# A bonus kept on feature rows, one output projection, biases on four tiles, and the last decay moved to the chunk's sum

## The edit

The bonus is summed by a product with r_k spread over all 64 features, so that it stands on feature rows, and is multiplied with values on feature rows, which ScalarE moves out of PSUM. head_sum and head_gate add it to the normed head and gate the sum; one projection of it serves the second norm, and gated_biases uses the same tile for the result. gated_biases runs as matmuls of 64x64 in two steps, with the gates transposed at full width so that they lie on both halves of the partitions. The keys are transposed for the state without the last decay; new_state applies it to the chunk's sum. The key factor and the half-and-half of the decay move from VectorE to ScalarE. The order of all engines and the places of the fill matmuls (keep_warm) are new.

```diff
 # GpSimd
-            def sum_outputs(q): ...
-            def written_hat(q): ...
-            def key_hat(q): ...
 # TensorE
             def project_vb(q):
-                for c in range(NCH):
-                    for a, b in CROSS:
-                        last = mm(bank(q, a)[dup[b], c * D:(c + 1) * D], Q[q].xm[dup[a], M_V, chunk_b(c, b)], sq[dup[a], W_V, :],
-                                  start=True, stop=True)
+                for a in range(2):
+                    last = mm(filled(bank(q, 0)[dup[a], :]), sq[dup[a], W_V, :], filled(Q[q].xm[dup[a], M_V, :]), start=True, stop=True)
-            def chunk_bonus(q):
+            def bonus_rows(q):
-                for c in range(NCH):
-                    for a, b in CROSS:
-                        last = mm(bank(q, 2 + a)[dup[b], c:c + 1], Q[q].rk[dup[a], chunk_b(c, b)], rk_col[dup[a], a:a + 1], start=True, stop=True)
+                for a in range(2):
+                    last = mm(bank(q, 2)[dup[a], :], rk_col[dup[a], 0:1].broadcast_to([D, D]), Q[q].rk[dup[a], :], start=True, stop=True)
             def hat(q, k):
-                turn(q, 3, (Q[q].bh, Q[q].kh)[k], "hats_turned")
+                turn(q, 3, (Q[q].bt, Q[q].kt)[k], "hats_turned")
-            def turn_bonus(q): ...
             def residual_rows(q):
                 centred(q, 0, Q[q].hT, centre, True, False)
-                centred(q, 0, Q[q].ogb, w_vo[:, 1, :], False, False)
             def gates(q):
-                    last = nc.tensor.transpose(bank(q, 2)[0:2 * EXPERTS, chunk(c)], Q[q].gate[:, 2 * c:2 * c + 2, :].rearrange("p a e -> p (a e)"),
-                                               eye[:])
+                    last = nc.tensor.transpose(bank(q, 2)[:, chunk(c)], Q[q].gate_twice[:, 2 * c * EXPERTS:2 * c * EXPERTS + P], eye[:])
-            def gated_biases(q):
...
+            def gated_biases(q, step):
+                if step == 0:
+                    pe.wait_ge(S[q]["act_done"], nth(q, "act_done"))
+                    pe.wait_ge(S[q]["gates_ready"], nth(q, "gates_ready"))
+                else:
+                    pe.wait_ge(S[q]["crossed"], nth(q, "crossed"))
+                for i in range(2):
+                    b = i if step else 1 - i
+                    for w, src, j in ((w_o, Q[q].ogT, i), (b_down, Q[q].gates_fm, 1 - i)):
+                        last = mm(bank(q, b)[dup[j], 0:NCH * HALF].rearrange("p (c t) -> p c t", c=NCH), w[dup[i]], fm(src)[dup[i], :, b, :],
+                                  start=step == 0, stop=False, skip_group_check=True)
+                if step == 0:
+                    last.then_inc(S[q]["crossed"], 1)
 # ScalarE
+            def key_factor(q):
+                activation(Q[q].t1, Q[q].aT[:], ACT.Identity, scale=half(K_A), bias=half_rest[:, K_A:K_A + 1]).then_inc(S[q]["k_factor"], 1)
+            def decay_sum(q):
+                activation(filled(Q[q].sig_w), filled(Q[q].sig_w), ACT.Identity, scale=0.5, bias=half_one[:]).then_inc(S[q]["sig_ready"], 1)
+            def projected_vb(q):
+                copy(filled(Q[q].bv[:]), filled(bank(q, 0))).then_inc(S[q]["vb_act"], 1)
 # VectorE
             def decay_scan(q):
-                ts(filled(t.sig_w), filled(t.sig_w), 0.5, 0.5, ALU.mult, ALU.add).then_inc(S[q]["sig_ready"], 1)
-            def key_factor(q): ...
             def new_keys(q):
-                stt(Q[q].k2[:], Q[q].t1, 1.0, Q[q].kT[:], ALU.add, ALU.mult).then_inc(S[q]["k2_ready"], 1)
+                tt(filled(Q[q].k2[:]), filled(Q[q].t1), filled(bank(q, 3)), ALU.mult).then_inc(S[q]["k2_ready"], 1)
-            def move_bonus(q): ...
             def head_bonus(q):
-                tt(rows(Q[q].bv[:]), tokens_of(q, 0), Q[q].bonus.rearrange("p (c a) -> p a c", a=2).unsqueeze(3).broadcast_to([P, 2, NCH, D]), ALU.mult).then_inc(S[q]["bv_ready"], 1)
+                tt(Q[q].bv[:], Q[q].bv[:], bank(q, 2), ALU.mult).then_inc(S[q]["bv_ready"], 1)
             def new_state(q, c):
                 if c == 0:
-                    nc.vector.tensor_copy(t.state[:], new).then_inc(S[q]["st_ready"], 1)
+                    tt(t.state[:], new, wide(t.e_incl[:, 0:2, CHUNK - 1]), ALU.mult).then_inc(S[q]["st_ready"], 1)
                 else:
-                    tt(t.state[:], t.state_d[:], new, ALU.add).then_inc(S[q]["st_ready"], 1)
+                    for b in range(2):
+                        stt(t.state[:, b, :], new[:, b, :], t.e_incl[:, 2 * c + b, CHUNK - 1:CHUNK], t.state_d[:, b, :], ALU.mult, ALU.add).then_inc(
+                            S[q]["st_ready"], 1)
-            def gate_bonus(q): ...
+            def head_sum(q):
+                stt(Q[q].ogT, bank(q, 2), v(GN_W), Q[q].bv[:], ALU.mult, ALU.add).then_inc(S[q]["og_part"], 1)
             def head_gate(q):
-                stt(Q[q].ogT, bank(q, 2), v(GN_W), Q[q].gT[:], ALU.mult, ALU.mult).then_inc(S[q]["og_ready"], 1)
+                stt(Q[q].ogT, Q[q].ogT, v(GN_B), Q[q].gT[:], ALU.add, ALU.mult).then_inc(S[q]["og_ready"], 1)
 # the order on VectorE up to quad 0's masks: before, then after
-  ... decay_scan(0) key_norms(0) key_factor(0) reading_down(0) token_steps(1) spread_inverse_norms(0) new_keys(0) mix(1, M_K)
-  removal_keys(0) removal_down(0) written_keys(0) keys_up(0) move_bonus(0) written_up(0) head_bonus(0) mix(1, M_R) mask(0, 0)
+  ... key_norms(0) decay_scan(0) token_steps(1) mix(1, M_K) mix(1, M_R) mix(1, M_G) spread_inverse_norms(0) new_keys(0) reading_down(0)
+  removal_keys(0) written_keys(0) removal_down(0) written_up(0) keys_up(0) key_norms(1) mix(1, M_V) head_bonus(0) mask(0, 0)
 # the end of the order on TensorE: before, then after
-  up(1, 7) down(1, 5) down(0, 7) down(1, 6) gated_biases(1) down(1, 7) gather(0, 0) gather(0, 1) gather(1, 0) gather(1, 1)
+  gated_biases(0, 1) gather(0, 0) up(1, 6) down(1, 5) up(1, 7) down(1, 6) gather(0, 1) gated_biases(1, 0) down(1, 7)
+  gated_biases(1, 1) gather(1, 0) gather(1, 1)
```

More of the change, by code:

```diff
@@ L110, in packed @@
     c["turned"] = np.concatenate([twice(w["attn_W_v"].T), twice(w["attn_W_o"].T), twice(w["attn_A_a"].T)], 1)
-    c["w_o"] = diagonal(w["attn_W_o"])
+    c["w_o"] = twice(w["attn_W_o"])
     c["w_g1"] = twice(w["attn_A_g"])
     c["w_g2"] = w["attn_B_g"]
-    c["rk_col"] = diagonal(w["attn_r_k"][:, None])
+    c["rk_col"] = twice(w["attn_r_k"][:, None])
     c["w_router"] = diagonal(w["ffn_Wr"])
@@ L160, in audio_tower @@
         masks = part(rest, REST, "masks", 3 + LEVELS)
-        w_router, router_b, rank, b_up = (part(rest, REST, n) for n in ("w_router", "router_b", "rank", "b_up"))
+        b_down, w_router, router_b, rank, b_up = (part(rest, REST, n) for n in ("b_down", "w_router", "router_b", "rank", "b_up"))
         w_down = part(rest, REST, "w_down", EXPERTS)
@@ L225, in tiles @@
             t.staged = own("staged_hats", 2 * COLS)
-            t.bh, t.kh = (t.staged[:, k * COLS:(k + 1) * COLS] for k in range(2))
-            t.ogT, t.xnT = t.bh, t.kh
-            t.bonus = own("bonus", GROUPS)
+            t.ogT, t.xnT = (t.staged[:, k * COLS:(k + 1) * COLS] for k in range(2))
             t.NA = own("NA", 2, NCH, 2, HALF)
@@ L306, in zero_padding @@
                 t = Q[q]
-                for tile in (t.delta, t.hT, t.sig_w, t.kk2, t.kT, t.aT, t.rT, t.gT, t.xm[:, M_V, :]):
+                for tile in (t.delta, t.k2, t.bv, t.hT, t.sig_w, t.kk2, t.kT, t.aT, t.rT, t.gT, t.xm[:, M_V, :]):
                     nc.gpsimd.memset(padding(tile[:]), 0.0)
@@ L840, in _ @@
             project_vb(0)
-            chunk_bonus(0)
-            project_early(1)
+            norms(1)
+            bonus_rows(0)
+            project_r(1)
             scores(0, 0)
             scores(0, 1)
-            project_r(1)
+            project_v(1)
             scores_n(0)
-            project_late(1)
+            project_g(1)
             level_y(0, 0)
             x_first(0)
-            norms(1)
+            turn_inverse_norms(1)
             level_z(0, 0)
-            project_v(1)
+            project_g2(1)
             level_y(0, 1)
+            level_t(0, 0)
             hat(0, 0)
-            level_t(0, 0)
-            project_g(1)
+            project_vb(1)
             level_z(0, 1)
-            turn_inverse_norms(1)
+            bonus_rows(1)
+            level_y(0, 2)
             hat(0, 1)
             level_t(0, 1)
-            level_y(0, 2)
-            project_g2(1)
+            scores(1, 0)
             level_z(0, 2)
-            project_vb(1)
-            chunk_bonus(1)
+            scores(1, 1)
             level_y(0, 3)
             level_t(0, 2)
-            scores(1, 0)
             level_z(0, 3)
-            scores(1, 1)
+            scores_n(1)
             level_y(0, 4)
             level_t(0, 3)
-            scores_n(1)
+            x_first(1)
+            level_y(1, 0)
+            level_z(0, 4)
             chunk_r(0, 0)
-            level_z(0, 4)
-            x_first(1)
+            level_z(1, 0)
             chunk_sa(0, 0)
-            level_y(1, 0)
+            hat(1, 0)
             chunk_state(0, 0)
```

(171 more changed lines are left out.)

216 lines of the change are left out of this document (86 added, 130 removed).

## The computation

```python
k = k * (1.0 + (a - 1.0) * k_a);  decay = jnp.exp(w)
def step(S, inp):                       # over the tokens
    sa = jnp.einsum('bvk,bk->bv', S, -kk_t)
    S = S * dec_t[:, None, :] + sa[:, :, None] * (kk_t * a_t)[:, None, :] + v_t[:, :, None] * k_t[:, None, :]
    return S, jnp.einsum('bvk,bk->bv', S, r_t)
o = (o - mu) * jax.lax.rsqrt(var + EPS) * gn_w + gn_b
o = o + jnp.sum(r * k * r_k, axis=-1, keepdims=True) * v       # the bonus
h = h + o * g @ W_o
...
for e in range(8):                      # on the normalised h
    y = y + (gelu(xn @ W1[e] + b1[e]) @ W2[e] + b2[e]) * w_full[..., e, None]
h = h + y
```

## Baseline

| | |
|---|---|
| time, median of 3 runs | 143.86 us (143.18 to 144.35) |
| profiled execution, its own time | 143.44 us |
| span in that profile, slowest core (core 0) | 141.7 us |
| TensorE matmul busy | 121.2 us (86%) |
| VectorE busy | 75.4 us (53%) |
| ScalarE busy | 63.6 us (45%) |
| GpSimd busy | 44.7 us (32%) |
| chain that ended last | TensorE 71%, VectorE 13%, ScalarE 4%, DMA 4% |

### One profiled run, no edit

One profiled execution on the slowest core, in us unless ns is written; L12 is line 12 of the kernel. 1 busy time (PEld: TensorE's weight loads), 2 busy tenths in 40 slices (PEclk: granted clock), 3 DMA queues, 4 the chain that ended last, 5 costly groups with the idle time before them and its releaser, 6 DMA issues.

```text
span 141.7 us, 6416 instructions; the slowest of 8 cores (139.8 to 141.7 us)
## 1 busy us (share of the span) xinstructions
PE 121.2 (86%) x2942; PEld 84.8 (60%) x2942; DVE 75.4 (53%) x154; ACT 63.6 (45%) x122; POOL 44.7 (32%) x69
## 2 busy tenths in 40 slices
PE   0099997799997989997987978987999999999990
PEld 0066674253574767876876866662565557577880
DVE  0340115988999978564415534259445753333532
ACT  4100254487138864351445351278674665645100
POOL 8003040536180805100004022004328133359940
PEclk9999999999999999999999999999999999999999
DMA  3970000400130000000000000000000000000004
GB/s 93 212 246 0 0 5 0 155 5 0 14 141 7 7 5 7 5 0 5 5 5 5 5 0 5 5 5 0 5 0 5 5 0 0 5 0 7 5 0 153
DMA packets 1211, 3.96 MB, mean 28 GB/s; under 512 B 144, under 2 KB 160, under 8 KB 1184
## 3 DMA queue, kind: packets, MB, share of 16 engines
q1 hardware_dynamic: 1184, 3.55, 8.5%
HBM read 3.03 MB, written 0.52 MB: 25 GB/s over the span
## 4 chain that ended last, share of the span: by engine, by line
PE 71%; DVE 13%; ACT 4%; DMA 4%; issue 4%; POOL 1%; SPq 0%; DVEq 0%
PE psum L780 12%; PE psum L451 10%; PE psum L767 10%; PE psum L408 6%; DMA late<-in_x 4%; PE psum L619 4%; PE psum L460 3%; PE psum L635 3%; PE psum L582 2%; PE psum L667 2%; DVE NA L1340 2%; PE psum L793 1%; PE psum L789 1%; POOL st L329 1%; PE psum L805 1%
## 5 line engine op out<-in xcount | busy, mean ns | idle before, releaser
L329 POOL TENSOR_TENSOR st<-st,minus_half 128x8 f32<-128x8 f32 x6 | 10.3, 1712 | 55.2 <-DVE st L1253 55.2
L364 POOL TENSOR_TENSOR kT<-kT,early 128x512 f32<-128x512 f32 x12 | 15.2, 1279 | 12.8 <-DVE early L1438 12.2
L1117 ACT ACTIVATE early<-psum,rest 128x512 f32<-128x512 f32 x24 | 15.4, 682 | 8.1 <-PE psum L767 8.0
L767 PE MATMUL psum<-staged_hats,w_up 64*64 64x512 f32 x128 | 17.3, 611 | 1.3 <-ACT early L1117 1.3
L1438 DVE TENSOR_TENSOR early<-psum,conv_sum_gate 128x512 f32<-128x512 f32 x14 | 9.6, 690 | 14.2 <-PE psum L780 12.9
L780 PEld LDWEIGHTS psum<-rest,early 128*64 128x64 f32 x384 | 12.2, 138 | 4.5 <-issue 2.0
L780 PE MATMUL psum<-rest,early 128*64 128x64 f32 x384 | 13.6, 224 | 0.0
L451 PE MATMUL psum<-late,w_step 128*64 128x248 f32 x32 | 5.8, 498 | 7.1 <-DMA late<-in_x 7.1
L1352 DVE TENSOR_TENSOR gate_rows<-psum,rest 128x512 f32<-128x512 f32 x10 | 6.9, 686 | 3.7 <-PE psum L619 3.6
L1092 ACT COPY aT_XT<-psum 128x512 f32<-128x512 f32 x8 | 4.7, 590 | 8.3 <-PE psum L408 8.3
L451 PEld LDWEIGHTS psum<-late,w_step 128*64 128x64 f32 x32 | 3.1, 179 | 8.5 <-issue 7.1
(11 more groups left out here) (210 smaller groups left out, 280.1 us busy)
## 6 DMA issues: line engine op xcount, KB each, us to landing
late<-in_x SPq DMA_DIRECT2D x2, 512.0 KB, 6.5
front<-in_front SPq DMA_DIRECT2D x1, 610.0 KB, 8.4
rest<-in_rest SPq DMA_DIRECT2D x1, 536.0 KB, 3.7
w_up<-in_up SPq DMA_DIRECT2D x1, 512.0 KB, 3.4
out<-sq_y SPq DMA_DIRECT2D x2, 256.0 KB, 2.1
first<-in_first SPq DMA_DIRECT2D x1, 268.0 KB, 3.2
b_down<-in_b_down SPq DMA_DIRECT2D x1, 8.0 KB, 3.9
```

The costliest lines, as they stand in the source:

```text
L329: nc.gpsimd.tensor_tensor(Q[q].st[:, 1, :], Q[q].st[:, 0, :], minus_half[:], ALU.pow).then_inc(S[q]["norm_rstd"], 1)
L364: nc.gpsimd.tensor_tensor(t.acc[:], t.acc[:], t.product[:, e % 2, :], ALU.add).then_inc(S[q]["added"], 1)
L767: last = mm(bank(q, k)[dup[b], :], w_up[dup[a], e, b * HALF:(b + 1) * HALF], Q[q].xnT[dup[a], :], start=True, stop=True)
L1117: activation(Q[q].hid[e % HID_SLOTS][a], bank(q, UP_BANKS[n % len(UP_BANKS)]), ACT.Gelu, bias=b_up[:, e:e + 1]).then_inc(S[q]["act_done"], 1)
```

## Timing with the edit

Change in run time: -3.3%.

The changed kernel took 139.13 us, median of 4 runs (138.87 to 139.40), against 143.91 us (143.18 to 144.35): ratio 0.967, 95% interval 0.963 to 0.972. Its profiled execution took 139.07 us with a span of 137.3 us on the slowest core, 4.4 us less than before. The granted clock is full in every slice of the work, as before. Executions in a slower state at a lower clock, as one of the kernel before with 156.79 us, are left out of the ratios.

The account below looks back on a forecast made before the run. VectorE and waits through it were taken to bound 18.5 to 62 us, TensorE from 101 us. Terms -2.0 -1.0 +0.3 -1.0 -1.0 +0.3 = -4.4 gave 139.4 us, 8 times in 10 between 136.3 and 142.6.

Parts of the forecast that it names:

- the wider gate transposes: Last stage, TensorE: transposing the gates at full width was to cost 0.3 us.
- The biases on four tiles: Last stage, TensorE: biases and output projection as eight 64x64 matmuls save about 1.0 us per quad, 2.0 in all.
- VectorE's relief in the front: Front: VectorE loses key factor, decay's half-and-half and bonus copy, 2.1 us over both quads; counted as 1.0 us gained.
- the wider products: Front, TensorE: new bonus and value rows add 2 us over both quads, eating part of VectorE's gain.
- The bonus: TensorE sheds bonus transpose (0.6 us per quad) and residual rows' second product (0.47); quad 1's, near 93 to 99 us, give about 1.0.
- The wait ahead of the experts: Between 94 and 101 us TensorE idles 1.5 us as residual_rows(1) waits behind the ranking; its going is worth perhaps 1.0.
- The last decay on the sum: Recurrence: state update becomes two instructions, 0.3 us lost; GpSimd's four hats lie off the path.
- The way to be slower: Front: three quad 1 mixes and wider products make quad 0 4 us late: 145.0 us; slower by over 1% given 0.06.

## Looking back

### Why the prediction was right on the time, and wrong on its main cause

**The time.** 139.4 us was forecast, with 136.3 to 142.6 as range; 139.13 was measured, from 143.91. That the two meet is luck. The forecast put 3.7 us of gain at the experts (biases, bonus and a wait, less the wider gate transposes), 1.0 in the front, and 0.3 of loss on the recurrence. By the profiled core 1.8 us were gained from quad 1's first chunk on, 3.3 between quad 0's first chunk and quad 1's, where the forecast had no gain, and none in the front, where quad 0's first chunk came 0.3 us later from the start of the front. A gain that was left out and terms that were too large cancel.

**The main cause: new work and new order together, and the order had no term.** The prediction added up the removed work and named the order only as a danger. With all of the new work, but the four engines in the order of the kernel before (new steps placed beside those that they follow), the kernel took 149.6 us: 5.9 us slower than before, and 10.5 us slower than with the new order. This is the step that failed: a term put at nothing decides whether the change gains or loses. The profiles show where: in the old order quad 0's first chunk came 2.7 to 3.4 us later behind its masks, the stretch from there to quad 1's first chunk was some 4 us longer (22.4 to 22.9 us against 18.2 to 18.9), and the one from there to the last gather 2.6 to 2.9 us longer on the cores that kept their clock there. These make about 9.4 us of the 10.5; on the slowest core the clock fell besides (0.84 from 88 to 99 us). With the new order up to quad 1's first chunk and the old one from there it took 144.5 us, 5.4 more than the changed kernel, of which 3.7 to 4.0 are the order on cores that kept their clock. The old order of the front with the new one of the experts was not run.

What the new order does is visible: TensorE is busy some 2 us more from the start of the front to quad 0's masks (14.66 us before, 16.72 after), where more of quad 1's projections stand; and between the two first chunks it has some 2 us less to do and idles 2.2 us instead of 3.6. In the old order the new steps lengthen chains: quad 1's squared keys stand behind two more steps on ScalarE, and TensorE waited 1.06 us for them. Whether this is the whole loss, and whether another placing of the new steps in the old order would avoid it, is not shown. Nor is the order the cause by itself: with parts of the old work put back one at a time in the new order the kernel lost 3.2, 1.8 and 0.5 us and gained 0.2, as told below. If these add, the new order with that old work would take about 144.4 us (an estimate), no better than before; as a whole this was not run.

**The biases on four tiles.** Forecast: 2.0 us saved in the expert stage, because TensorE is busy there all the time. TensorE's chain has 2.04 us for them instead of 4.24, so 2.2 saved; with full-width biases put back alone the kernel took 142.3 us, 3.2 more than the changed kernel. The mechanism was right and the term too small: of the 3.2, 2.8 are busy time of TensorE and 0.4 waits that the short second steps fill.

**VectorE's relief in the front.** Forecast: 2.1 us less work, of which 1.0 is left after the wider products on TensorE. With the key factor and the decay's half back on VectorE alone the kernel took 140.9 us, 1.8 more, for 1.9 us of instructions. So the relief counts nearly whole, though part of the 1.8 can be a scan that took 0.95 us longer beside a product on GpSimd. What the wider products took back was not run alone, but up to quad 0's first chunk nothing of the 1.0 is left.

**The bonus.** Forecast: 1.0 us, as quad 1's transposes and second product lie where TensorE is short. With them put back for both quads the kernel took 139.6 us, 0.5 more, within the error of the comparison; in the profiles the stretch with quad 1's part is 0.3 us longer on every core, and the one with quad 0's 0.6 on average. So a third of the term is there: TensorE waits up to 1.23 us near these places, which can take up the work. The wider gate transposes cost 0.59 us for 0.44 twice, the forecast 0.3.

**The wait ahead of the experts.** Forecast: TensorE's 1.5 us of idle time between 94 and 101 us shrink by 1.0, because the rows of quad 1's second norm (residual_rows) were read as waiting behind the ranking of the experts for the gated bonus. The chain that ended last did pass through the ranking and the gated bonus, but TensorE's timeline of the kernel before shows that little of the idle time hung on it:

```profile
95.11 1.09 PE L767 MATMUL psum<-staged_hats,w_up 64*64 64x512 f32 x8 [0.46 <-ACT early L1117]
...
97.01 1.09 PE L767 MATMUL psum<-staged_hats,w_up 64*64 64x512 f32 x8 [0.81 <-ACT early L1117]
...
98.31 0.69 PE L460 MATMUL psum<-front,hT 64*64 64x64 f32 x32 [0.21 <-DVE ogb L1385]
```

Two up steps of the experts waited 0.46 and 0.81 us for ScalarE's activations, and the gated bonus (ogb) held TensorE for 0.21 us only. So the wait was misread: of the 1.0 at most 0.2 could go with the bonus alone. The idle time did not shrink either. From quad 1's first chunk to the last gather TensorE idled 2.2 us before (9.90 - 8.76 + 43.40 - 42.33) and 3.4 us after (10.90 - 8.61 + 40.60 - 39.47). The ranking now stands ahead of the copy of quad 1's last sa, and that one wait is 1.23 us; in exchange the first down starts at 96.5 us instead of 102.8.

**The last decay on the sum.** Forecast: 0.3 us lost on the recurrence, GpSimd's products off the path. With the decay back on the keys the kernel took 138.9 us, no different from 139.1. In the profiles the stretch from quad 1's first chunk on was then 0.2 us shorter, so the loss on the recurrence is about as forecast; but quad 0's first chunk came 0.3 to 0.4 us later behind its masks, so the products are not quite off the path, and the two cancel.

**The way to be slower.** The prediction's case for 145.0 us was that three mixes of quad 1 ahead of quad 0's masks, with the wider products, make quad 0 late. Two more mixes stand there than before (M_G and M_V; M_K and M_R did already). The masks came 1.3 us later, but VectorE's timeline after shows it waiting 0.60 us there for TensorE's scores:

```profile
41.61 0.74 DVE L1323 COPY_PREDICATED NA<-rest,psum 128x512 f32<-128x512 int32 x1 [0.60 <-PE psum L556]
```

So TensorE, busy 16.72 of 17.10 us up to there, held the masks, and not the mixes. Quad 0's first chunk was only 0.6 us late, quad 1's 2.7 early and the experts done earlier, so the delay was more than made up.

### What to carry to other kernels

Where two independent halves share in-order engines, price a change together with its order: the same steps took 139.1 us in an order made for them and 149.6 us in one that was made for others. Check where a gain lies, and not only its size: here the sum met the time while the largest part of the gain lay in a stretch that had no term. Work that leaves an engine paid where others wait for it or its windows are full (VectorE in the front: 1.9 us of instructions, 1.8 us of time; TensorE at the experts: 2.2 us on the chain, 3.2 of time) and less where there are waits to take it up (2.1 us of TensorE's work, 0.5 of time). Before a wait is put into a sum, read which step's row names it. Short independent steps can also fill small waits that one long step can't (0.4 us here).

### What the runs showed of the hardware that was not expected

Short waits went with a fall of the clock on some cores. With the old order at the experts the longest wait that the trace names on TensorE around the fall is 1.30 us, yet on three of eight cores (3, 4 and 6) the granted clock was 0.50, the lower of its two levels (1.2 and 2.4 GHz), from 94 to 98 us; on core 0 it had fallen earlier (0.79 from 82 to 90 us). One up step of the experts took 1.99 us there (core 4), against 1.09 at full clock, and the stretch from quad 1's first chunk to the last gather took 57.4 to 57.9 us, against 55.2 to 55.5 on the four cores that kept their clock. From 82 to 94 us TensorE had been busy 2.42 to 3.58 us of every 4 on the three, and 2.21 to 3.40 on core 5, which kept its clock. What decides between the cores is left open.

A product on GpSimd and the scan on VectorE held each other up. Timelines of VectorE and of GpSimd, first with the key factor back on VectorE, then of the kernel after (each with two inputs from SBUF):

```profile
47.49 2.17 DVE L1262 TENSOR_TENSOR_SCAN early<-keep,sig_w 128x512 f32<-128x512 f32 x1
...
47.28 1.30 POOL L339 TENSOR_TENSOR rk<-rT,k_kt 128x512 f32<-128x512 f32 x1 [4.35 <-DVE k_kt L1276]
```

```profile
46.86 1.22 DVE L1273 TENSOR_TENSOR_SCAN early<-keep,sig_w 128x512 f32<-128x512 f32 x1
...
47.09 2.06 POOL L339 TENSOR_TENSOR rk<-rT,k_kt 128x512 f32<-128x512 f32 x1 [4.07 <-DVE k_kt L1282]
```

The one that starts first takes 1.30 or 1.22 us, and the other, with 2.17 or 2.06 us, ends 1.1 us after it (49.66 against 48.58, 49.15 against 48.08). In the kernel before, a product of VectorE with two inputs from SBUF took 1.31 us beside the same product on GpSimd, and 0.69 elsewhere. The Trainium skill names in the "GPSIMD Engine Reference", section 1 (Specifications), a contention of GpSimd with VectorE instructions that have two SBUF inputs; the rows agree, with 0.95 us added to the scan and 0.76 to GpSimd's product where they came second.
